# An adaLN block with lightning attention and an NVFP4 feed-forward: small inputs in one transfer, decay and mask work first on ScalarE, chunks 2 and 3 behind the value tiles, the gate row earlier, and GpSimd's parked low parts behind a split

## Chip, cores and metric

One NeuronCore of a Trainium2 chip runs the whole block in one launch. The metric is the device time of one execution in microseconds (us), as the median of several runs.

## What is computed

The input x has 2048 tokens of 512 features. The reference, cut to what matters:

```python
mod = (silu(c) @ wmod)                     # six rows of 512: sa, ca, ga, sb, cb, gb
ga, gb = guarded(ga), guarded(gb)          # sign times max(|.|, 0.25)
h = layernorm(x) * (1 + ca) + sa
qkv = h @ Wqkv + bqkv                      # 16 heads of 32
scores = (q k^T) * exp(-slope * (i - j)), i >= j, in blocks; state S carried with exp(-slope * block)
x = x + ga * ((o_intra + o_inter) @ Wout + bout)
h = layernorm(x) * (1 + cb) + sb
x = x + gb * (down @ (gelu(gate @ h) * (up @ h)))     # the three weights are 4-bit codes with scales
```

## The kernel before

The kernel is five hand-ordered instruction queues that meet in semaphores. Tokens go in 16 chunks of 128; two chunks make a unit of 256 columns for the q and k projections. fp32 operands are split in a high and a low float16 part, and each product is three matmuls (`three`, lines 1093 to 1097). The high part is cast by ScalarE, the low part is what is left, by VectorE or GpSimd.

**Opening.** SyncE issues the loads in the order of lines 274 to 317. Tiny inputs (c, slopes in two layouts, the q and k bias columns) come in seven transfers, of which six carry `in_small`. `mod_sum` (line 758) makes one row of the modulation as four VectorE instructions over 128x512; `mod_columns` and `mod_row_mm` (lines 1074, 1069) sum it over partitions on TensorE. `stats1`, `ln1_rstd`, `normalise1`, `ln1` (transposes), `modulate1` and `lo1` carry a chunk through the first layernorm on VectorE, GpSimd, VectorE, TensorE, ScalarE and VectorE; chunks 0 and 1 have a path of their own (lines 606 to 613, 909 to 912, 1145 to 1151). `wqkv_hi` and `wq_split` split a third of Wqkv each. `qk_tile` (line 1099) makes one of eight q and k tiles of a unit, `qk_out` brings it out of its bank on ScalarE and `split_qk` makes its low part (and, for q, the decayed q) on VectorE; four banks are in use, so tile i from 4 on waits for the split of tile i-4. `v_tile` and `v_out` do the values. The decay tables and the four masks are made by `decay_exp` (line 570), `mask_args` and `mask_cut` on GpSimd (lines 419 and 426) and `mask_exp` on ScalarE. `guard` makes the gate row ga.

**Slots.** Then each engine goes through `slot(n)` for n = 0 to 15: VectorE at line 942, ScalarE at 635, TensorE at 1225, GpSimd at 447. A slot holds the attention of chunk n, the output projection of chunk n-1, the second layernorm of chunk n-2, and the q, k and v tiles of the next unit: tiles 0 to 5 in an even slot, 6 and 7 and two value tiles in an odd one. In slot 0 GpSimd makes the low part of Wout (line 461, four instructions), behind `ln1_rstd(5)`, and VectorE makes the gated Wout (line 959) and the bias row (lines 961 to 966). `decayed_k`, the masked scores (line 950), `att_lo`, `residual` and `ln2_normalise` are VectorE's part of a slot.

**Parked units.** The first four weight units of the feed-forward are decoded early: in slots 5, 7, 9 and 11 VectorE decodes one (`pre_decode`), in the slots after these GpSimd adds (`pre_sums`) and ScalarE casts (`pre_hi`), and in slots 7, 9, 11 and 13 GpSimd takes the low part (`pre_lo`, line 410, two instructions over 128x896), before anything else of its slot. SyncE then stores both parts to HBM and loads them back when attention is over.

**Feed-forward.** After the slots each engine loops over 8 chunks of 512 hidden columns by 8 steps, with two levels of block products on TensorE (line 1283) that fill it.

Of the kernel before, what the change touches and what calls it, by code (L numbers as in the profile page):

```python
# [8 lines left out]
ALU = mybir.AluOpType  # L9
ACT = mybir.ActivationFunctionType  # L10

P = 128
N = 2048
D = 512
# [49 lines left out]
def adaln_block_kernel(nc, x, wmod, cond, wqkv, bqkv, bqk_cols, wout, bout, slopes, slopes_rg, codes, scales, w0, out):  # L64
    with ExitStack() as ctx:
# [3 lines left out]
        def sem(name):  # L69
# [8 lines left out]
        wm_in = [h2_f32[:, 8192 + j * 2048:8192 + (j + 1) * 2048].rearrange("p (k n) -> p k n", k=KT) for j in range(2)]  # L78
# [23 lines left out]
        colsum = [stage[:, j * D:(j + 1) * D] for j in range(2)]  # L102
# [39 lines left out]
        cT, ce, c1, sil = (small[:, 4 * j:4 * j + 4] for j in range(4))  # L142
        spart = small[:, 16:20]
        nsp = small[:, 20:24]
        bdec = small[:, 24:28]
        bqk = small[:, 28:36]
# [13 lines left out]
        slp = small[:, 76:92]  # L160
        tick, tick_x = small[:, 92:93], small[:, 93:94]
# [10 lines left out]
        in_small, in_wmod0, in_wmod1, in_wout = (  # L172
            sem(n) for n in ("in_small", "in_wmod0", "in_wmod1", "in_wout"))
        in_x = [sem(f"in_x{v}") for v in range(NU)]
        in_cond, in_rows = sem("in_cond"), sem("in_rows")
        in_wmod = [in_wmod0, in_wmod1]
# [13 lines left out]
        mask_arg, bias_done = sem("mask_arg"), sem("bias_done")  # L190
# [82 lines left out]
        def _(sp):  # L273
            sp.dma_start(cT, cond).then_inc(in_cond, 16)
            wm = wmod.rearrange("(k p) (s n) -> p k s n", p=P, s=6)

            def load_wmod(j):
                wait(sp, colsum_done, j - 1)
                sp.dma_start(wm_in[j % 2], wm[:, :, MODS.index(PIECES[j]), :]).then_inc(in_wmod[j % 2], 16)
# [30 lines left out]
            sp.dma_start(wo_in, wout.rearrange("(k p) n -> p k n", p=P)).then_inc(in_wout, 16)  # L310
# [46 lines left out]
        def _(pool):  # L357
# [61 lines left out]
            def mask_args(r):  # L419

                out_ = mask_r[:, r, :].rearrange("p (g i) -> p g i", g=KT)
                head = nsl.rearrange("p (g r) -> p g r", r=R)[:, :, r]
                TT(out_, difc.unsqueeze(1).to_broadcast([P, KT, C]), head.unsqueeze(2).to_broadcast([P, KT, C]),
                   ALU.mult).then_inc(mask_arg, 1)

# [21 lines left out]
            def slot(n):  # L447
# [4 lines left out]
                if not odd and 0 < pre <= GU:  # L452
                    pre_lo(pre - 1)
# [64 lines left out]
        def _(act):  # L518
            act.wait_ge(in_cond, 16)
# [39 lines left out]
            def wqkv_hi(j):  # L559
                act.wait_ge(in_wq[j], 16)  # L560
                for k in range(KT):
# [42 lines left out]

            wqkv_hi(0)
# [9 lines left out]
            act.wait_ge(in_small, 16 * 6)  # L615
            act.wait_ge(const_done, 1)
            for i in range(8):
                qk_out(0, i)
                if i == 0:
                    wqkv_hi(2)  # L620
                elif i == 1:
                    decay_exp()
                elif i == 2:
                    modulate1(2)
                    mask_exp(0)
                elif i == 3:
                    mask_exp(1)
                elif i == 4:
                    mask_exp(2)
                elif i == 5:  # L630
                    modulate1(3)
                    mask_exp(3)
            mod_rows(0)
# [93 lines left out]
        def _(dve):  # L727
# [24 lines left out]
            dve.wait_ge(in_cond, 16)  # L752
# [5 lines left out]
            def mod_sum(j):  # L758

                dve.wait_ge(in_wmod[j % 2], 16 * (j // 2 + 1))  # L760
                wait(dve, col_mm, (0, 0, 1, 2, 2, 3)[j])
                wait(dve, mod_mm, (0, 0, 0, 0, 1, 1)[j])
                w, t = wm_in[j % 2], colsum[j % 2]
                link0(V.tensor_scalar(t, w[:, 0, :], sil[:, 0:1], None, ALU.mult))
                for k in range(1, KT):
                    ins = V.scalar_tensor_tensor(t, w[:, k, :], sil[:, k:k + 1], t, ALU.mult, ALU.add)  # L766
                    if k < KT - 1:
                        link0(ins)
                ins.then_inc(colsum_done, 1)
# [127 lines left out]

            stats1(0, 2)
# [4 lines left out]
            wq_split(0, range(2))  # L903
            columns(0)
            wq_split(0, range(2, KT))
# [495 lines left out]
```

## Time and profile before

| | us |
|---|---|
| median of 3 runs | 1224.2 |
| lowest, highest | 1222.51, 1226.55 |
| the profiled execution | 1227.85 |
| its span in the profile | 1226.0 |
| TensorE busy in it | 1184.6 |

The span is the time from the first to the last instruction that the profiler saw in one execution; the execution's own time is 1.85 us more. All rows further down are of that execution, with times counted from the span's start. A group of instructions gives start, length, engine, line, operation, the tile written and those read, their shapes and the count; the square bracket says how long the engine stood idle before it and what ended that. Durations of neighbours overlap a little, since an instruction begins while the one ahead drains.

### The profile page before, as it was taken

The numbers are of one execution on the slowest core, as the hardware profiler recorded it, in microseconds if no ns is written. First come the engines' busy times: TensorE is split into PE (matmuls) and PEld (weight loads), VectorE is DVE, ScalarE is ACT, GpSimd is POOL, SyncE is SP. The second block draws the span as 40 slices with busy tenths as digits, with TensorE's granted clock in tenths as the row PEclk, the third lists the DMA queues.
The fourth block names the chain that finished last, engine by engine and source line by source line (L and its number), as shares of the span: only waits on it lengthen the run. The fifth ranks groups of instructions, "written<-read, shape, count | busy, mean of one in ns | idle before, by whom it ended". The sixth has DMA issues, their size and how long they took to land.

```text
span 1226.0 us, 26698 instructions
## 1 busy us (share of the span) xinstructions
PE 1184.6 (97%) x10638; PEld 862.1 (70%) x10638; DVE 929.8 (76%) x1400; ACT 590.7 (48%) x1083; POOL 345.0 (28%) x399
## 2 busy tenths in 40 slices
PE   4789999999999999999999999999999999999998
PEld 3557666666777777777777777777777777777775
DVE  6867888877788768857885786688668857885555
ACT  5535556554555445444544544455445444544433
POOL 2222255443244024303420441044024303420000
PEclk9989999999999999999999999999999999999999
DMA  9310111113111001101110111011001101100001
GB/s 333 132 35 3 36 50 49 49 49 139 35 35 36 18 18 35 34 18 36 35 36 1 35 34 35 18 35 34 20 18 34 34 18 31 38 0 1 35 34 69
DMA packets 26671, 53.24 MB, mean 43 GB/s; under 512 B 2512, under 2 KB 4560, under 8 KB 26320
## 3 DMA queue, kind: packets, MB, share of 16 engines
q1 hardware_dynamic: 26576, 51.93, 12.8%
q8 instruction: 65, 1.06, 0.4%
q14 instruction: 30, 0.25, 0.1%
HBM read 44.06 MB, written 7.86 MB: 42 GB/s over the span
## 4 chain that ended last, share of the span: by engine, by line
PE 87%; DVE 7%; ACT 2%; POOL 2%; issue 1%; DMA 0%; SPq 0%; POOLq 0%; ACTq 0%; DVEq 0%
PE banks L1283 47%; PE banks L1095 12%; PE banks L1097 12%; PE banks L1096 12%; DVE mp L950 1%; PE banks L1220 1%; PE banks L1214 1%; PE banks L1087 1%; DVE ht L803 1%; DVE h L816 1%; ACT banks L533 0%; DVE stage L766 0%; DVE wa L810 0%; PE banks L1082 0%; DVE wb L836 0%
## 5 line engine op out<-in xcount | busy, mean ns | idle before, releaser
L1283 PE MATMUL banks<-h,wa 128*128 (+1 forms) x2688 | 299.0, 273 | 0.2 <-DVE mp L1041 0.2
L1283 PE MATMUL banks<-h,wb 128*128 (+1 forms) x2688 | 298.7, 273 | 0.5 <-issue 0.5
L1283 PEld LDWEIGHTS banks<-h,wb 128*128 128x128 f16 x2688 | 262.9, 98 | 38.3 <-issue 1.5
L1283 PEld LDWEIGHTS banks<-h,wa 128*128 128x128 f16 x2688 | 263.0, 98 | 37.7 <-issue 0.7
L1029 DVE TENSOR_TENSOR banks<-banks,mp 128x512 f32<-128x512 f32 x64 | 44.7, 698 | 163.6 <-ACT mp L690 163.6
L1049 DVE TENSOR_TENSOR mp<-mp 128x512 f16<-128x512 f32 x128 | 152.9, 1220 | 3.3
L445 POOL TENSOR_TENSOR wb<-ht,wb 128x896 f16<-128x896 f32 (+1 forms) x48 | 85.1, 1792 | 137.6 <-ACT wb L603 137.6
L699 ACT ACTIVATE mp<-banks 128x512 f32<-128x512 f32 x128 | 70.9, 597 | 100.4 <-DVE banks L1031 100.4
L1034 DVE SCALAR_TENSOR_TENSOR mp<-mp,banks 128x512 f32<-128x512 f32 x128 | 82.3, 684 | 46.4 <-ACT mp L699 46.4
L399 POOL TENSOR_TENSOR ht<-ht 128x256 f32<-128x256 f32 x28 | 20.3, 726 | 305.0 <-DVE ht L878 305.0
L1095 PE MATMUL banks<-wa 128*128 128x256 f16 (+1 forms) x320 | 95.6, 299 | 8.6 <-DVE wb L836 6.2
L690 ACT COPY mp<-banks 128x512 f32<-128x512 f32 x64 | 37.5, 586 | 130.1 <-PE banks L1283 130.1
L716 ACT CAST mp<-mp 128x512 f16<-128x512 f32 x128 | 78.9, 617 | 41.6 <-DVE mp L1041 41.3
L445 POOL TENSOR_TENSOR wa<-ht,wa 128x896 f16<-128x896 f32 (+1 forms) x40 | 68.6, 1734 | 104.0 <-ACT wa L603 104.0
L1095 PE MATMUL banks<-wa,mp 128*128 128x512 f16 x256 | 97.0, 379 | 0.0
L1096 PE MATMUL banks<-wa,mp 128*128 128x512 f16 x256 | 97.0, 379 | 0.0
L1097 PE MATMUL banks<-wa,mp 128*128 128x512 f16 x256 | 97.0, 379 | 0.0
L1095 PE MATMUL banks<-wb,mp 128*128 128x512 f16 x256 | 97.0, 379 | 0.0
L1096 PE MATMUL banks<-wb,mp 128*128 128x512 f16 x256 | 97.0, 379 | 0.0
L1097 PE MATMUL banks<-wb,mp 128*128 128x512 f16 x256 | 97.0, 379 | 0.0
L1096 PE MATMUL banks<-wa 128*128 128x256 f16 (+1 forms) x320 | 95.3, 298 | 0.0
L1097 PE MATMUL banks<-wa 128*128 128x256 f16 (+1 forms) x320 | 95.3, 298 | 0.0
(165 smaller groups left out, 1835.2 us busy)
## 6 DMA issues: line engine op xcount, KB each, us to landing
stage<-codes SPq DMA_DIRECT2D x48, 256.0 KB
stage<-scales SPq DMA_DIRECT2D x48, 256.0 KB
h<-wmod SPq DMA_DIRECT2D x6, 1024.0 KB, 7.5
xs<-x SPq DMA_DIRECT2D x8, 512.0 KB, 7.9
out<-xs SPq DMA_DIRECT2D x16, 256.0 KB, 2.2
wa<-w SPq DMA_DIRECT2D x2, 1792.0 KB, 7.6
h<-wqkv SPq DMA_DIRECT2D x3, 1024.0 KB, 10.7
w<-wb SPq DMA_DIRECT2D x4, 448.0 KB, 2.9
```

Source lines behind the costliest of these rows:

```text
L399: TT(s3, a11, a21, ALU.subtract)
L445: TT(lo, unit_f32(wf, i, part), hi, ALU.subtract).then_inc(wlo_done, 1)
L690: nc.scalar.copy(V_sb, B[2]).then_inc(V_saved, 1)
L699: nc.scalar.activation(halves(T[b]), gate_of[b], ACT.Square, scale=1.0 / W_SCALE).then_inc(sq_done, 1)
L716: nc.scalar.copy(zhl[:, j % 2, b, 0, :].rearrange("p (q h u) -> p h q u", q=GC, h=2), T[b].rearrange("p (h q u) -> p h q u", h=2, q=GC)).t ...
L1029: V.tensor_tensor(B[3], B[3], V_sb, ALU.add).then_inc(V_added, 1)
L1034: V.scalar_tensor_tensor(halves(T[b]), halves(T[b]), 1.0 / GELU_B, gate_of[b], ALU.add, ALU.mult).then_inc(u_done, 1)
L1049: V.tensor_tensor(zhl[:, j % 2, b, 1, :].rearrange("p (q h u) -> p h q u", q=GC, h=2), T[b].rearrange("p (h q u) -> p h q u", h=2, q=GC), ...
L1095: T_.matmul(out_, whi, mhi, start=start, stop=False)
L1096: T_.matmul(out_, whi, mlo, start=False, stop=False)
L1097: return T_.matmul(out_, wlo, mhi, start=False, stop=stop)
L1283: ins = T_.matmul(out_, w[ws], h[hs], start=start and m == 0 and th == 0 and k == 0, stop=False, skip_group_check=True)
```

## The change

- Host side, c, the slopes (in both layouts) and the bias columns are put in one array `cols` of 128x32, and one transfer at the head of SyncE's queue brings it. The seven small transfers and `in_small`, `in_cond` go.
- A third buffer for the modulation weights: piece 2 is loaded ahead of the second third of Wqkv, without a wait; the third third of Wqkv, then x unit 1, Wout and the two bias rows follow. `colsum` has a place for each of four sums, so waits for reuse go.
- The negated slopes are made ahead of the silu on VectorE. ScalarE makes the decay tables and all four masks before it touches Wqkv. A mask is now four activations over 128x128 with the slope as the scale, straight from the distances; GpSimd's `mask_args` goes. GpSimd cuts masks 0 and 1 after the second third of Wqkv is split, and masks 2 and 3 after `ln1_rstd(2, 2)`. The state's decay table is one VectorE instruction near the start in place of four later on.
- VectorE: piece 2 of the modulation is summed in two halves ahead of and behind the first low parts; the last third of Wqkv is split one tile at a time between the q and k splits; `stats1(2, 2)`, `normalise1(2)` and `(3)` come after the splits 4 to 6; `lo1(2)`, `stats1(4)`, `lo1(3)` and `normalise1(4)` come after the gate row, between and behind the value tiles.
- TensorE: the transposes of chunks 2 and 3 stand behind value tiles 0 and 1, and the matmul of the gate row behind q tile 3. ScalarE's copy of the gate row stands behind `qk_out(0, 3)`, and `modulate1(2)` and `(3)` behind all eight tiles.
- VectorE in slot 0: `att_lo(0)` and the splits 0 to 3 of unit 1 now stand ahead of the bias row, the splits 4 and 5 behind it, and `stats1(5)` and `normalise1(5)` behind those.
- GpSimd waits in slots 7, 9, 11 and 13 for split 3 of the unit whose first tiles were made one slot earlier, before `pre_lo`.

```diff
@@ SyncE @@
-            sp.dma_start(cT, cond).then_inc(in_cond, 16)
+            sp.dma_start(cols_in, cols).then_inc(in_cols, 16)
...
-                wait(sp, colsum_done, j - 1)
-                sp.dma_start(wm_in[j % 2], wm[:, :, MODS.index(PIECES[j]), :]).then_inc(in_wmod[j % 2], 16)
+                wait(sp, colsum_done, j - 2)
+                sp.dma_start(wm_in[j % 3], wm[:, :, MODS.index(PIECES[j]), :]).then_inc(in_wmod[j % 3], 16)
...
             load_wq(0)
+            load_wmod(2)
             load_wq(1)
+            load_wq(2)
             load_x(1)
-            for r in range(R):
-                sp.dma_start(spart[HD * r:HD * r + HD, :],
-                             slopes_rg[r:r + 1, :].to_broadcast([HD, KT])).then_inc(in_small, 16)
-            row = slopes.rearrange("(a n) -> a n", a=1)
-            sp.dma_start(slp, row.to_broadcast([P, H])).then_inc(in_small, 16)
-            sp.dma_start(bqk, bqk_cols).then_inc(in_small, 16)
-            load_wq(2)
-            load_wmod(2)
+            sp.dma_start(wo_in, wout.rearrange("(k p) n -> p k n", p=P)).then_inc(in_wout, 16)
@@ GpSimd, slot(n) @@
                 if not odd and 0 < pre <= GU:
+                    pool.wait_ge(qk_lo, (n // 2 + 1) * 8 + KT)
                     pre_lo(pre - 1)
@@ GpSimd, opening @@
-            for r in range(R):
-                mask_args(r)
+            pool.wait_ge(wq_lo, 2 * KT)
+            for r in range(2):
+                mask_cut(r)
             ln1_rstd(2, 2)
-            for r in range(R):
+            for r in range(2, R):
                 mask_cut(r)
@@ ScalarE @@
-                act.wait_ge(mask_arg, r + 1)
-                nc.scalar.activation(mask_r[:, r, :], mask_r[:, r, :], ACT.Exp).then_inc(exp_done, 1)
+                for g in range(KT):
+                    ins = nc.scalar.activation(mask_r[:, r, g * C:(g + 1) * C], difc, ACT.Exp,
+                                               scale=nsl[:, g * R + r:g * R + r + 1])
+                ins.then_inc(exp_done, 1)
...
+            act.wait_ge(const_done, 1)
+            decay_exp()
+            for r in range(R):
+                mask_exp(r)
             wqkv_hi(0)
@@ VectorE, opening, new order @@
+            V.tensor_tensor(sdec[:, :].rearrange("p (g d) -> p g d", g=KT), ones[:, :].rearrange("p (g d) -> p g d", g=KT),
+                            bdec.unsqueeze(2).to_broadcast([P, KT, HD]), ALU.mult).then_inc(sdec_done, 1)
...
+            wq_split(0)
             columns(0)
+            mod_sum(2, range(2))
...
+            mod_sum(2, range(2, KT))
             wq_split(1)
             dve.wait_ge(exp_done, 6)
             split_qk(0, 0)
+            wq_split(2, range(1))
+            split_qk(0, 1)
+            wq_split(2, range(1, 2))
+            split_qk(0, 2)
+            wq_split(2, range(2, 3))
+            split_qk(0, 3)
+            wq_split(2, range(3, KT))
+            split_qk(0, 4)
+            stats1(2, 2)
+            split_qk(0, 5)
+            split_qk(0, 6)
             normalise1(2)
             normalise1(3)
...
             split_qk(0, 7)
             dve.wait_ge(mod_row, 1)
             guard(ga_bc, ht2[0], ht2[1])
+            dve.wait_ge(in_rows, 32)
             v_out(0)
+            lo1(2)
+            stats1(4)
             v_out(1)
+            lo1(3)
+            normalise1(4)
@@ VectorE, slot 0, behind the gated Wout @@
+                    att_lo(0)
+                    for i in range(KT):
+                        split_qk(1, i)
                     V.tensor_tensor(bga, bga, ga_bc, ALU.mult).then_inc(gates_done, 1)
...
+                    for i in range(KT, 6):
+                        split_qk(1, i)
@@ TensorE, opening @@
-                if i == 2:
-                    pe.wait_ge(col_done, 1)
-                    ln1(2)
-                if i == 5:
-                    pe.wait_ge(hlo_done[0], 1)
-                    ln1(3)
-            mod_row_mm(0)
+                if i == 3:
+                    mod_row_mm(0)
...
             v_tile(0)
+            pe.wait_ge(col_done, 1)
+            ln1(2)
             pe.wait_ge(qk_lo, 6)
             v_tile(1)
+            pe.wait_ge(hlo_done[0], 1)
+            ln1(3)
```

## Rows read from the trace of the kernel before

**Rows 1.** The page's busy times.

```profile
PE 1184.6 (97%) x10638; PEld 862.1 (70%) x10638; DVE 929.8 (76%) x1400; ACT 590.7 (48%) x1083; POOL 345.0 (28%) x399
```

**Rows 2.** Windows: stretch, length, busy us of PE, PEld, DVE, ACT, POOL, PEclk, DMA, GB/s.

```profile
14.60:53.30 38.70, 27.64 (x263) 19.11 (x262) 30.92 (x63) 22.49 (x56) 12.01 (x12) 0.96 0.71 250
53.30:69.65 16.35, 10.98 (x164) 9.36 (x164) 13.74 (x29) 9.77 (x23) 6.26 (x8) 0.97 0.01 1
60.00:80.00 20.00, 14.70 (x212) 9.66 (x213) 14.89 (x30) 5.13 (x13) 7.52 (x12) 0.83 0.17 53
```

**Rows 3.** TensorE's waits between 90 and 290 us: us in total, times, longest.

```profile
PE banks L1095 <- DVE wb L836: 4.3, 5, 1.2
```

**Rows 4.** TensorE's timeline in slot 6, at tile 4.

```profile
167.40 0.28 PE L1095 MATMUL banks<-wa 128*128 128x256 f16 x1 [1.22 <-DVE wb L836]
```

**Rows 5.** VectorE's timeline in slot 4 and in slot 6.

```profile
128.53 0.55 DVE L803 TENSOR_SCALAR ht<-xs,small 128x512 f32<-128x512 f32 x1 [0.72 <-POOL small L385]
129.60 1.08 DVE L816 TENSOR_TENSOR h<-hc,h 128x896 f16<-128x896 f32 x1
...
161.90 2.09 DVE L803 TENSOR_SCALAR ht<-xs,small 128x512 f32<-128x512 f32 x1 [0.72 <-POOL small L385]
...
164.51 2.17 DVE L816 TENSOR_TENSOR h<-hc,h 128x896 f16<-128x896 f32 x1
```

**Rows 6.** GpSimd's timeline, start of slot 6's token sums, and slot 7's parked unit.

```profile
140.77 0.45 POOL L391 TENSOR_TENSOR hc<-hc 128x128 f32<-128x128 f32 x1 [12.27 <-ACT hc L547]
...
161.83 3.91 POOL L416 TENSOR_TENSOR h<-h,wb 128x896 f16<-128x896 f32 x2
```

**Rows 7.** ScalarE's timeline in the opening.

```profile
13.49 2.19 ACT L562 ACTIVATE wa<-h 128x512 f16<-128x512 f32 x4 [10.86 <-DMA h<-wqkv]
...
26.78 1.26 ACT L575 ACTIVATE qdec<-mp,small 128x128 f32<-128x128 f32 x4
```

**Rows 8.** VectorE's timeline in the opening.

```profile
5.34 1.28 DVE L783 BATCH_NORM_STATS2 small<-xs 128x6 f32<-128x512 f32 x2 [2.03 <-DMA xs<-x]
...
28.08 0.42 DVE L832 TENSOR_TENSOR ht<-banks,qdec 128x256 f32<-128x256 f32 x1 [2.54 <-ACT qdec L575]
...
34.77 2.61 DVE L926 TENSOR_SCALAR sdec<-ones,small 128x32 f32<-128x32 f32 x4
...
51.02 2.29 DVE L950 TENSOR_TENSOR mp<-banks,mp 128x2048 f32<-128x2048 f32 x1 [0.39 <-PE banks L1097]
```

**Rows 9.** Two VectorE lines, whole span: ns min/median/max, first and last start in us.

```profile
L766 DVE SCALAR_TENSOR_TENSOR stage<-h,small,stage x18: 750/752/1631, 9.6 to 117.9; 128x512 f32<-128x512 f32 x18
...
L822 DVE SCALAR_TENSOR_TENSOR wa<-h,wa x12: 679/681/952, 14.6 to 32.8; 128x512 f16<-128x512 f32 x12
```

**Rows 10.** GpSimd's timeline in the opening and in slot 0.

```profile
38.62 1.39 POOL L430 TENSOR_TENSOR mp<-mp 128x512 f32<-128x512 f32 x1 [1.57 <-ACT mp L568]
...
59.39 4.67 POOL L461 TENSOR_TENSOR wb<-h,wb 128x512 f16<-128x512 f32 x4
```

**Rows 11.** VectorE's timeline from slot 0 into slot 1.

```profile
53.23 2.49 DVE L959 SCALAR_TENSOR_TENSOR h<-h,wa 128x512 f32<-128x512 f32 x4
...
59.45 1.37 DVE L796 TENSOR_SCALAR ht<-xs,small 128x512 f32<-128x512 f32 x1 [1.00 <-POOL small L379]
...
66.20 0.48 DVE L764 TENSOR_SCALAR stage<-h,small 128x512 f32<-128x512 f32 x1
...
68.95 0.68 DVE L894 TENSOR_TENSOR kd<-banks,kdec 128x512 f32<-128x512 f32 x1
```

**Rows 12.** ScalarE's timeline in slot 0.

```profile
56.44 0.60 ACT L580 ACTIVATE att_hl<-banks 128x512 f16<-128x512 f32 x1
```

**Rows 13.** TensorE's timeline: tiles 4 and 5 of unit 1, and slot 1's projection.

```profile
62.14 0.28 PE L1095 MATMUL banks<-wa 128*128 128x256 f16 x1 [2.34 <-DVE wb L836]
...
64.77 0.60 PE L1087 MATMUL banks<-ident,ht 128*128 128x128 f32 x4
...
69.85 0.58 PE L1127 MATMUL banks<-wa,halves 128*128 128x512 f16 x1 [2.64 <-issue]
```

More of the change, by code:

```diff
@@ L61, with adaln_block_kernel @@
 GELU_B = 0.044715
-def adaln_block_kernel(nc, x, wmod, cond, wqkv, bqkv, bqk_cols, wout, bout, slopes, slopes_rg, codes, scales, w0, out):
+def adaln_block_kernel(nc, x, wmod, cols, wqkv, bqkv, wout, bout, codes, scales, w0, out):
     with ExitStack() as ctx:
@@ L77, in adaln_block_kernel @@
         wo_in = h2_f32[:, 6144:8192].rearrange("p (k n) -> p k n", k=KT)
-        wm_in = [h2_f32[:, 8192 + j * 2048:8192 + (j + 1) * 2048].rearrange("p (k n) -> p k n", k=KT) for j in range(2)]
+        wm_in = [h2_f32[:, 8192 + j * 2048:8192 + (j + 1) * 2048].rearrange("p (k n) -> p k n", k=KT) for j in range(3)]
         h2_last = (NT - 1) * H_TILE
@@ L101, in adaln_block_kernel @@
         scl = [stage[:, i * 1024 + D:(i + 1) * 1024] for i in range(2)]
-        colsum = [stage[:, j * D:(j + 1) * D] for j in range(2)]
+        colsum = [stage[:, j * D:(j + 1) * D] for j in (0, 1, 2, 3, 0, 1)]
         idxi = stage[:, 1024:1024 + P].bitcast(I32)
@@ L141, in adaln_block_kernel @@
         small = sb("small", [P, 144])
-        cT, ce, c1, sil = (small[:, 4 * j:4 * j + 4] for j in range(4))
-        spart = small[:, 16:20]
+        ce, c1, sil = (small[:, 4 * j:4 * j + 4] for j in range(1, 4))
         nsp = small[:, 20:24]
         bdec = small[:, 24:28]
-        bqk = small[:, 28:36]
+        cols_in = small[:, 64:96]
+        cT, spart = cols_in[:, 0:4], cols_in[:, 4:8]
+        bqk, slp = cols_in[:, 8:16], cols_in[:, 16:32]
         nsl = small[:, 36:52]
@@ L159, in adaln_block_kernel @@
         rs = small[:, 63:64]
-        slp = small[:, 76:92]
-        tick, tick_x = small[:, 92:93], small[:, 93:94]
+        tick, tick_x = small[:, 0:1], small[:, 1:2]
         ints = sb("ints", [P, 1], I32)
@@ L557, in hi2, with wqkv_hi @@
                 nc.scalar.copy(h2_out(m, 0), hc_in(m)).then_inc(hhi_done[1], 1)
-            def wqkv_hi(j):
+            def wqkv_hi(j, tiles=range(KT)):
                 act.wait_ge(in_wq[j], 16)
-                for k in range(KT):
+                for k in tiles:
                     nc.scalar.activation(wqkv_hl[:, j, 0, k, :], wq_in[j][:, k, :], ACT.Copy,
@@ L756, in _, with mod_sum @@
             V.tensor_tensor(sil, cT, ce, ALU.mult).then_inc(silu_done, 1)
[L758 to L766, printed above, removed]
+            def mod_sum(j, tiles=range(KT)):
+                dve.wait_ge(in_wmod[j % 3], 16 * (j // 3 + 1))
+                if j > 3:
+                    dve.wait_ge(col_mm, j - 3)
+                w, t = wm_in[j % 3], colsum[j]
+                for k in tiles:
+                    if k == 0:
+                        ins = V.tensor_scalar(t, w[:, 0, :], sil[:, 0:1], None, ALU.mult)
+                    else:
+                        ins = V.scalar_tensor_tensor(t, w[:, k, :], sil[:, k:k + 1], t, ALU.mult, ALU.add)
                     if k < KT - 1:
                         link0(ins)
-                ins.then_inc(colsum_done, 1)
+                    else:
+                        ins.then_inc(colsum_done, 1)
             def columns(ln):
@@ L912, in _ @@
                                 ALU.subtract).then_inc(hlo_first, 1)
-            stats1(2, 2)
+            mod_sum(2, range(2, KT))
             wq_split(1)
@@ L916, in _ @@
             split_qk(0, 0)
+            wq_split(2, range(1))
[9 more added lines that the diff above has]
+            split_qk(0, 6)
             normalise1(2)
             normalise1(3)
-            split_qk(0, 1)
-            wq_split(2, range(2))
-            split_qk(0, 2)
-            wq_split(2, range(2, KT))
-            split_qk(0, 3)
-            lo1(2)
-            for g in range(KT):
-                ins = V.tensor_scalar(sdec[:, g * HD:(g + 1) * HD], ones[:, 0:HD], bdec[:, g:g + 1], None, ALU.mult)
-            ins.then_inc(sdec_done, 1)
-            split_qk(0, 4)
-            mod_sum(2)
-            split_qk(0, 5)
-            stats1(4)
-            lo1(3)
-            split_qk(0, 6)
             split_qk(0, 7)
-            normalise1(4)
-            dve.wait_ge(in_rows, 32)
             dve.wait_ge(mod_row, 1)
             guard(ga_bc, ht2[0], ht2[1])
+            dve.wait_ge(in_rows, 32)
             v_out(0)
+            lo1(2)
+            stats1(4)
             v_out(1)
+            lo1(3)
+            normalise1(4)
             def slot(n):
@@ L974, in slot @@
                     ln2_normalise(n - 1)
-                att_lo(n)
+                if n > 0:
+                    att_lo(n)
                 if n == 5:
```

69 lines of the change are left out of this document (26 added, 43 removed).

## The prediction

> **What bounds the kernel now.** I start with the busy times: TensorE works 1184.6 of 1226.0 us, so no other engine's work matters by itself, only what keeps TensorE waiting [rows 1]. The windows then say where it waits. TensorE is full in the feed-forward and nearly full from 80 us on; in 60 to 80 us it works only 14.70 us, and at a mean granted clock of 0.83 [rows 2]. So two places can pay: the stretch up to the output projection of slot 1, which begins at 69.85 us behind 2.64 us of idle time [rows 13], and small stalls inside the slots. What is gained ahead of 69.85 us goes through to the end, because from there TensorE has its whole order of work ready, and the parts around it hang on it.
>
> TensorE's waits between 90 and 290 us name the second place: 4.3 us in five waits, the longest 1.2, on VectorE's low part of a q or k tile [rows 3]. The timeline puts one at tile 4 of slot 6 [rows 4]; tile 4 needs the bank of tile 0, which is free once its low part is made. Slots 8 and 10 show the same 1.22, slot 12 shows 0.18, and the fifth wait, 0.5 us at slot 13's scores, is of another kind. VectorE's timeline gives the reason. In slot 4 the second normalisation takes 0.55 and the low part of h2 takes 1.08; in slot 6 the same two take 2.09 and 2.17 [rows 5]. GpSimd is in its two instructions of a parked low part from 161.83, for 3.91 us, across both [rows 6]. VectorE does not run slowly there, it stands until a GpSimd instruction ends.
>
> **The change, part by part.**
>
> *GpSimd's wait.* It moves the parked low part of slots 7, 9, 11 and 13 behind split 3, when VectorE's next work reads its data from PSUM banks. VectorE gets back (2.09 - 0.55) + (2.17 - 1.08) = 2.6 us ahead of the splits [rows 5], more than the 1.22 that tile 4 waits [rows 4]. So the stalls go whole: 3 x 1.22 + 0.18 = **3.85 us**. Queued behind the waiting instruction are GpSimd's token sums. In slot 5 GpSimd stands idle for 12.27 us before them, until 140.77 [rows 6]. Split 3 of slot 4 ends near 129.60 + 1.0 + 4 tiles of 1.31 = 135.9 (a tile is half of 64.77 - 62.14 [rows 13]); 3.9 us more is 139.8, so 1.0 us of cover is left. If it went, token sums and ScalarE's `hi2` would be late next. The store to HBM starts some 6 us later, and the next unit needs it two slots on.
>
> *Inputs.* Six of seven tiny issues go. The first transfer carries 16 KB for 2 KB, in as many pieces; VectorE now waits for it before anything, but the first x lands only at 5.34 [rows 8], and that covers it. Piece 2 of the modulation, 1 MB, goes ahead of the second third of Wqkv. Three transfers of 1 MB land between 5.34 and 13.49 [rows 7, 8], so 2.7 us each: the two thirds come by 18.9 and 21.6, x unit 1 by 23.0. ScalarE comes to the second third only behind the eight instructions for chunks 0 and 1, which follow the first third of 13.49 and the columns. The cost is nothing, covered by ScalarE's earlier work and, for x, by the later place of `stats1(2, 2)`.
>
> *Decay and masks.* Four table activations of 128x128 take 1.26 [rows 7]; with sixteen for the masks that makes 6.3 us, ended by about 10 us. ScalarE is idle for 10.86 us until 13.49 [rows 7], and this hides it. In return VectorE no longer stands for 2.54 us before its first split [rows 8], GpSimd's four products go, and so does `sdec`'s block of 2.61 us, of which some 0.65 is work.
>
> *VectorE's opening.* It bounds this stretch. Let P be the end of slot 0's masked scores, 53.31 us now [rows 8]. From 14.60 to P VectorE is busy for 30.92 us [rows 2]. Of this it was blocked for 2.0 us in `sdec` [rows 8], for 0.88 in one instruction of `mod_sum(2)` (1.631 where the median is 0.752) and for 0.27 in one split of Wqkv (0.952 for 0.681) [rows 9]; 0.9 more (`sdec`, the constants) now lies ahead of it. That leaves 26.9 us. I put back these waits: 1.2 for ScalarE's pace in the first low parts; 1.0 at two splits of Wqkv beside masks 0 and 1; 0.35 for the reciprocal roots; 2.1 at `normalise1(2)` and `(3)`, since GpSimd starts on masks 2 and 3 (1.39 each [rows 10]) in the instant in which it has released them; 1.5 at `lo1(3)`, whose chain (four transposes, 0.60 [rows 13]; four activations as in [rows 7]; a cast as long as 0.60 [rows 12]) is covered by only two instructions now that it stands behind value tile 1; 0.35 for small gaps. Sum 6.5. P = 14.6 + 26.9 + 6.5 = **48.0**, 5.3 us earlier. Bounds for what the two pairs of masks cost VectorE: nothing, or four whole instructions, 5.6 us, against my 3.1.
>
> The Trainium skill, in SBUF — State Buffer, section Who interferes with whom, says that a VectorE instruction with two inputs in SBUF and a GpSimd one that reads SBUF lock each other out for a whole instruction. By that rule the splits of Wqkv pay as I have it. If the one split at 0.952 were chance [rows 9], P would be 1.0 earlier.
>
> *Slot 0.* Here the change has a price. Let S be the start of slot 1's projection, 69.85. It waits for `decayed_k(1)`, which ends at 69.63 [rows 11]. From P on VectorE is busy for 13.74 us of 16.35 [rows 2], 0.8 of it blocked in a normalisation of 1.37 beside GpSimd's low part of Wout [rows 11]; so 12.9 is work. In the new order `att_lo(0)` comes right behind the gated Wout, which ends at 55.7 [rows 11], but ScalarE has its high part only at 57.04 [rows 12]: 1.4 idle. The splits 0 to 3 then follow TensorE's tiles: 1.0 idle. `stats1(5)` comes behind all six splits and the bias row, at P + 10.7 in place of P + 4.2. GpSimd's queue has its reciprocal root ahead of the four instructions for Wout, 4.67 us [rows 10], so these move to P + 12.6. VectorE waits 1.0 for the root, is blocked 0.8 in `normalise1(5)`, and then comes to `mod_sum(3)`, which used to start at 66.20, long after GpSimd was done [rows 11]. Now its four instructions meet the rest of GpSimd's. The nearest row is the same line beside a mask cut of 1.39 us: 0.88 lost for one [rows 9, 10]; `sdec` shows that the engines then take turns, each VectorE instruction behind one of GpSimd's. Three turns at 1.15 less the overlap, and a short one: 3.3 us. Bounds: nothing, or 4.67. So S = P + 12.9 + 1.4 + 1.0 + 1.0 + 0.8 + 3.3 + 0.3 = P + 20.7, where it was P + 16.5. The opening gives 5.3, slot 0 takes 4.2: S = 68.7, a gain of **1.15 us**.
>
> *Clock.* The projection of slot 1 now starts after TensorE's idle time, and the mean granted clock of 0.83 in its 20 us [rows 2] means that a third of them ran at the lower of the two levels, 1.2 GHz. With tile 5 ended near P + 9 and S at P + 20.7, TensorE idles for some 9 us, so it starts at the lower level again. I take the same cost, no difference.
>
> **Sum.** 3.85 + 1.15 = 5.0 us. Against the profiled execution's own 1227.85 this gives 1222.85. That execution lies 3.65 above the median of 1224.2, so against the median I forecast **1219.2**. A difference under about 0.3%, 3.7 us, can't be told from none with this kernel.
>
> **Rivals.**
>
> *The opening's gain stays (20%).* `mod_sum(3)` is not held in slot 0. For it: the 0.88 is a single instruction of 18. Against it: the three others in [rows 5, 11]. S = 48.0 + 17.4 = 65.4, total 4.45 + 3.85 = 8.3: **1215.9**.
>
> *Cold tiles in slot 0 (22%).* From the end of value tile 1 to P TensorE has only some 4 us of work in 9. Its clock may fall there, as it does ahead of the projection of slot 1 [rows 2, 13], and the tiles 0 to 3 of unit 1, on which the splits wait, then take double: 1.3 to 5 us for one to four tiles. S = 70 to 73.7, total 3.7 to 0: 1220.5 to 1224.2, in the middle **1222.2**.
>
> *The parked wait doesn't do what it says (6%).* Tile 4 would be held by something else, ScalarE's pace in the first place. In slot 4, with the same order and without GpSimd, it isn't. 1224.2 - 1.15 = **1223.0**.
>
> *GpSimd late in four slots (4%), slower.* Place: slots 7, 9, 11, 13, behind the new wait. The parked low part ends later than ScalarE's modulation, token sums wait, then `hi2`, and behind it in ScalarE's queue `att_hi` and the next tiles. Price: all that is beyond the 1.0 us of cover, four times. It decides for slower by over 0.3% from 2.2 us in each slot beyond the cover, (5.0 + 3.7) / 4; with 2.3 it gives **1228.4**. Against it: an instruction of the pair lasts 1.95 even while it contends [rows 6].
>
> **Numbers.** The forecast has 48%, with its own range of 1217 to 1221.5. Below 1220.5 lie most of it (36), the first rival (20) and a little of the second (2): faster 0.58. Slower is the last rival and the far end of cold tiles together with a worse lock: 0.06. Same: 0.36. The range goes from 1215.0, the first rival with cheaper masks, to 1224.3, cold tiles in full.
>
> **What would show it.** Right: no wait of 1.22 at tile 4 in slots 6, 8 and 10, the second normalisation at 0.55 and the low part at 1.08 there, GpSimd's pair beside VectorE's split 4; P at 48; `normalise1(2)` or `(3)` over 1 us; `mod_sum(3)` over 5 us in place of 2.8; S at 68.7, TensorE idle for about 9 us before it. Wrong: `mod_sum(3)` in 2.8 us, S near 65, or tiles 0 to 3 of unit 1 at 2.6 us each.

## The result and the profile after

| | before | after |
|---|---|---|
| median of 20 runs, us | 1225.18 | 1221.32 |
| lowest, highest | 1222.51, 1227.27 | 1219.67, 1223.55 |
| the profiled execution | 1227.85 | 1221.19 |
| its span | 1226.0 | 1219.0 |

The ratio is 0.9969, with a 95% interval of 0.9962 to 0.9976: 3.8 us less, just over the 3.7 us that were called the bound of what can be told. The forecast was 5.0 less. The two profiled executions differ by 6.7 us, far more than the medians: the one of before, 1227.85, lies above all twenty of its timed runs. That gap turned out to be the main thing to explain.

The page's head and its clock row (tenths of full speed in 40 slices):

```profile
span 1219.0 us, 26696 instructions
...
PEclk9989999999999999999999999999999999999999
```

TensorE's waits between 90 and 285 us. The 4.3 us in five waits of [rows 3] are one of 0.5, the one at slot 13's scores:

```profile
PE banks L1195 <- DVE wa L799: 2.0, 11, 0.2
PE banks L1089 <- DVE wb L825: 0.5, 1, 0.5
```

VectorE's timeline in slot 6, to be laid beside [rows 5]: the second normalisation (now line 792) and the low part of h2 (805) are back at the lengths of slot 4.

```profile
159.79 0.55 DVE L792 TENSOR_SCALAR ht<-xs,small 128x512 f32<-128x512 f32 x1 [0.71 <-POOL small L379]
...
160.85 1.08 DVE L805 TENSOR_TENSOR h<-hc,h 128x896 f16<-128x896 f32 x1
```

GpSimd's timeline behind them: the parked pair starts after split 3, and the token sums still wait for ScalarE, 1.50 us later, so the cover held (1.0 us was forecast).

```profile
165.84 3.74 POOL L410 TENSOR_TENSOR h<-h,wb 128x896 f16<-128x896 f32 x2 [6.09 <-DVE wb L825]
171.07 0.46 POOL L385 TENSOR_TENSOR hc<-hc 128x128 f32<-128x128 f32 x1 [1.50 <-ACT hc L536]
```

ScalarE's timeline in the opening: sixteen mask activations end at 8.91 us, and 4.44 us of its idle time are left.

```profile
4.15 4.76 ACT L557 ACTIVATE mp<-mp,small 128x128 f32<-128x128 f32 x16
13.35 2.19 ACT L551 ACTIVATE wa<-h 128x512 f16<-128x512 f32 x4 [4.44 <-DMA h<-wqkv]
```

VectorE's timeline from the splits of Wqkv (line 811) to `decayed_k(1)` (883):

```profile
25.68 1.37 DVE L811 SCALAR_TENSOR_TENSOR wa<-h,wa 128x512 f16<-128x512 f32 x1
...
27.64 1.09 DVE L811 SCALAR_TENSOR_TENSOR wa<-h,wa 128x512 f16<-128x512 f32 x1
...
34.22 2.89 DVE L785 TENSOR_SCALAR ht<-xs,small 128x512 f32<-128x512 f32 x2 [0.48 <-POOL small L373]
...
45.30 2.28 DVE L938 TENSOR_TENSOR mp<-banks,mp 128x2048 f32<-128x2048 f32 x1
...
51.33 0.69 DVE L837 SCALAR_TENSOR_TENSOR att_hl<-banks,att_hl 128x512 f16<-128x512 f32 x1 [1.35 <-ACT att_hl L571]
...
60.87 1.37 DVE L785 TENSOR_SCALAR ht<-xs,small 128x512 f32<-128x512 f32 x1 [1.00 <-POOL small L373]
62.16 1.37 DVE L752 TENSOR_SCALAR stage<-h,small 128x512 f32<-128x512 f32 x1
63.56 3.94 DVE L754 SCALAR_TENSOR_TENSOR stage<-h,small,stage 128x512 f32<-128x512 f32 x3
67.43 0.68 DVE L883 TENSOR_TENSOR kd<-banks,kdec 128x512 f32<-128x512 f32 x1
```

P, the end of the masked scores, is 45.30 + 2.28 = 47.58. The splits of Wqkv beside the mask cuts lose 0.69 and 0.41 against their 0.68; `normalise1(2)` and `(3)` take 2.89 where a pair takes 1.0. `mod_sum(3)` goes from 62.16 to 67.50, 5.3 us. GpSimd's low parts of Wout, on the other side of it:

```profile
60.80 5.29 POOL L449 TENSOR_TENSOR wb<-h,wb 128x512 f16<-128x512 f32 x4
```

TensorE's timeline at the projection of slot 1 (S) and at the state update that follows it (U, below). [rows 13] had S at 69.85 behind 2.64 us:

```profile
68.32 0.58 PE L1121 MATMUL banks<-wa,halves 128*128 128x512 f16 x1 [8.34 <-issue]
...
73.49 0.46 PE L1195 MATMUL banks<-wb,kd 128*32 128x32 f32 x32
```

The windows for the 20 us of [rows 2] show what TensorE pays: a mean clock of 0.74, where the first profile of before had 0.83.

```profile
60.00:80.00 20.00, 11.68 (x144) 7.28 (x145) 14.28 (x20) 2.32 (x6) 10.23 (x14) 0.74 0.00 1
```

### The profile page after: what moved, and what is told of

It reads as the page before. It is cut to its first block, busy times and chain, and to the rows that moved or that the text cites. A ratio compares the mean times of both kernels' runs of the same rounds, so it can differ in the third digit from the quotient of the medians.

```text
span 1219.0 us, 26696 instructions
## 1 busy us (share of the span) xinstructions
PE 1183.7 (97%) x10638; PEld 863.1 (71%) x10638; DVE 923.5 (76%) x1397; ACT 593.8 (49%) x1095; POOL 340.4 (28%) x395
## 2 busy tenths in 40 slices
DMA packets 26200, 53.31 MB, mean 44 GB/s; under 512 B 2032, under 2 KB 4080, under 8 KB 25840
## 3 DMA queue, kind: packets, MB, share of 16 engines
q1 hardware_dynamic: 26096, 51.93, 12.7%
q8 instruction: 65, 1.06, 0.3%
## 4 chain that ended last, share of the span: by engine, by line
PE 90%; DVE 6%; ACT 1%; POOL 1%; issue 1%; POOLq 0%; DVEq 0%; ACTq 0%
PE banks L1276 48%; PE banks L1089 13%; PE banks L1091 12%; PE banks L1090 12%; DVE mp L938 2%; PE banks L1207 1%; PE banks L1213 1%; PE banks L1081 1%; DVE wa L799 1%; PE banks L1195 1%; DVE wa L811 0%; POOL wb L449 0%; PE banks L1076 0%; PE banks L1168 0%; DVE wb L825 0%
## 6 DMA issues: line engine op xcount, KB each, us to landing
xs<-x SPq DMA_DIRECT2D x8, 512.0 KB, 12.7
```

## The experiments

Three names are used: P and S as in the prediction, and U, the start of the 32 matmuls of slot 1's state update, which come right behind the projection. Behind U all kernels are ordered alike, but for GpSimd's wait and for the three kernels that move `mod_sum(3)` into slot 1, so U carries what the clock did to the projection too. Ratios are to the kernel before on the same chip, with 95% intervals; differences in us are the ratio's of 1225.

### The wait alone, and all but the wait

The wait alone, in the kernel before:

```diff
                 if not odd and 0 < pre <= GU:
+                    pool.wait_ge(qk_lo, (n // 2 + 1) * 8 + KT)
                     pre_lo(pre - 1)
```

> The kernel before with nothing but GpSimd's wait ahead of the parked low parts. My account: the four stalls at tile 4 of slots 6, 8, 10 and 12 go and nothing else moves, so 3.85 us less than before (ratio 0.9969), S stays at 69.85 us, and no token sum is late. Rival A (the two parts of the change add up only in one trace, the wait is worth half because something else holds tile 4): 1 to 2 us less. Rival B (the opening and slot 0 give nothing at all): this kernel is as fast as the full change, 3.9 us less, which the first account also allows within 1.2 us; the next three runs tell these apart.

And the changed kernel without it:

```diff
                 if not odd and 0 < pre <= GU:
-                    pool.wait_ge(qk_lo, (n // 2 + 1) * 8 + KT)
                     pre_lo(pre - 1)
```

> The changed kernel without GpSimd's wait. My account: the stalls of 1.22 us at tile 4 come back in slots 6, 8 and 10 and the normalisation there takes 2.09 us again; it is 1 to 1.5 us faster than before (ratio 0.999), 3.9 slower than the changed kernel. Rival B: no difference from before (ratio 1.000 within 0.0005).

The wait alone gives 1220.34, ratio 0.9955 (0.9938 to 0.9972): 5.5 us less, as much as the whole change or more. The changed kernel without it takes 1226.6, ratio 1.0013 (1.0002 to 1.0024): 1.6 us more than before, where my sum had 1.15 less. The first expectation, a ratio of 0.9969, is still inside its interval, though the middle came out 1.7 us beyond it. The second missed: the time has the other sign. TensorE's waits with the wait alone, 90 to 285 us:

```profile
PE banks L1203 <- DVE wa L811: 2.0, 11, 0.2
PE banks L1096 <- DVE wb L837: 0.5, 1, 0.5
```

The stalls are gone here as in the changed kernel. Their worth can be read from the start of the state update of slot 4 to that of slot 14: 162.9 us in the profile of before and in the changed kernel without the wait, 158.3 with the wait alone and in the changed kernel. TensorE's timeline has these starts, of before and then of the changed kernel:

```profile
125.00 0.46 PE L1202 MATMUL banks<-wb,kd 128*32 128x32 f32 x32 [0.15 <-DVE wa L810]
...
287.93 0.46 PE L1202 MATMUL banks<-wb,kd 128*32 128x32 f32 x32
```

```profile
123.02 0.46 PE L1195 MATMUL banks<-wb,kd 128*32 128x32 f32 x32 [0.15 <-DVE wa L799]
...
281.30 0.46 PE L1195 MATMUL banks<-wb,kd 128*32 128x32 f32 x32
```

The wait is worth 4.65 us, not 3.85. So Rival B comes near for the total: opening and slot 0 give nothing, or cost a little.

### The kernel before, looked at again

> The kernel before once more, for a second profile and the spread of its executions. The kernel with GpSimd's wait alone came out 5.3 us faster and the change without it 1.2 slower than before, where my sum had 3.85 and 1.15 faster. Account 1 (the profiled execution of before was an unlucky one): the clock stays at the lower level for 3.4 us instead of 6.8 in this profile, state update 1 starts near 74 us in place of 75.5, and the span is 1224 to 1225. Account 2 (nothing of the kind, the spread lies outside the opening): the same times at state update 1 as in the first profile within 0.3 us.

> The kernel before in a third profile. If the lower clock falls on different places from one execution to the next, the stretch of 3.4 or 6.8 us lies elsewhere again, and state update 1 starts anywhere from 72.5 to 75.5 us; if it is tied to the program, it starts at 74.3 within 0.3 us.

The medians of before_again agree with before (ratio 1.0007, 0.9995 to 1.002). S and U in its profile and in the third one; the last row is the third one's windows for the 20 us of [rows 2]:

```profile
69.74 0.38 PE L1127 MATMUL banks<-wa,halves 128*128 128x512 f16 x1 [2.63 <-issue]
...
74.32 0.46 PE L1202 MATMUL banks<-wb,kd 128*32 128x32 f32 x32
```

```profile
66.90 0.38 PE L1127 MATMUL banks<-wa,halves 128*128 128x512 f16 x1 [2.67 <-issue]
...
69.79 0.46 PE L1202 MATMUL banks<-wb,kd 128*32 128x32 f32 x32
```

```profile
60.00:80.00 20.00, 16.81 (x239) 11.61 (x238) 15.42 (x31) 6.12 (x15) 4.47 (x9) 1.00 0.16 54
```

The same program has U at 75.47, 74.32 and 69.79 us in three executions. In the third the clock stays at the upper level from 60 to 80 us, and the projection takes 2.9 us where it took 5.6 and 4.6. Its span of 1220.1 is 5.9 below the first profile's. So neither account of the first expectation is enough (the profile came 0.5 us from Account 1's U), and the expectation's "anywhere from 72.5 to 75.5" was still too narrow. With the masked scores' ends:

| kernel | P | S | S - P | U | U - S |
|---|---|---|---|---|---|
| before, first profile | 53.31 | 69.85 | 16.5 | 75.47 | 5.6 |
| before, again | 51.58 | 69.74 | 18.2 | 74.32 | 4.6 |
| before with the wait alone | 51.30 | 69.36 | 18.1 | 73.94 | 4.6 |
| before, third | 50.34 | 66.90 | 16.6 | 69.79 | 2.9 |
| changed | 47.58 | 68.32 | 20.7 | 73.49 | 5.2 |
| changed, without the wait | 47.54 | 68.03 | 20.5 | 72.99 | 5.0 |

Four profiles of the old opening have U at 73.4 in the mean, two of the new one at 73.2.

Of the 5.7 us between U in the first and in the third profile of before, 2.7 lie in the projection, none in S - P, and 3.0 in P. VectorE's timelines of the two show what P's part is made of; the first one's `sdec` is in [rows 8]:

```profile
49.35 0.69 DVE L864 SCALAR_TENSOR_TENSOR wb<-banks,bv_bc 128x512 f32<-128x512 f32 x1 [1.90 <-PE banks L1097]
```

```profile
34.84 1.04 DVE L926 TENSOR_SCALAR sdec<-ones,small 128x32 f32<-128x32 f32 x4
...
46.37 0.69 DVE L864 SCALAR_TENSOR_TENSOR wb<-banks,bv_bc 128x512 f32<-128x512 f32 x1 [0.83 <-PE banks L1097]
```

The block of `sdec` takes 2.61 us in the first profile, where GpSimd cuts three masks without a pause from 32.80 to 37.05, and 1.04 in the third, where it pauses from 35.42 to 36.48; that is 1.6 us. The wait for value tile 1 is 1.90 in place of 0.83, 1.1 us more, with a mean clock of 0.50 from 42 to 44 us in the first profile and 1.00 in the third. So about half of P's spread is the lock between VectorE and GpSimd and not the clock. The new opening has neither: P is 47.3 to 47.6 in all seven profiles that have it without further change.

### What holds S in the changed kernel

Four kernels alter slot 0 of the changed one.

stats_early puts `stats1(5)` ahead of `att_lo(0)`:

```diff
+                    stats1(5)
                     att_lo(0)
                     for i in range(KT):
                         split_qk(1, i)
...
-                if n + 5 < NCH:
+                if 0 < n < NCH - 5:
                     stats1(n + 5)
```

> The changed kernel with one move: stats1(5) in slot 0 stands ahead of att_lo(0), where VectorE idles for 1.35 us, so GpSimd's low parts of Wout run beside the splits, which read PSUM, and are done before mod_sum(3). My account (the lock and the late root cost slot 0 some 5 us): mod_sum(3) takes 2.8 us in place of 5.3, the wait of 1.0 us for the root and the 0.8 in normalise1(5) go, S moves from 68.3 to about 62.5, and TensorE may keep its full clock: 5 to 7.5 us less than the changed kernel, 9 to 11 less than before. Rival C (S is held by ScalarE and TensorE's tiles, not by the lock): under 2 us less than the changed kernel.

1216.48, ratio 0.9933 (0.9915 to 0.995); against the changed kernel's 0.9969 that is 4.4 us less. S and U:

```profile
63.30 0.59 PE L1122 MATMUL banks<-wa,halves 128*128 128x512 f16 x1 [3.09 <-issue]
...
67.55 0.46 PE L1196 MATMUL banks<-wb,kd 128*32 128x32 f32 x32
```

S moved by 5.0 of the 5.8 us expected, and the clock was still down in the projection: U is 4.25 behind S. The total came in 0.6 under the range that I gave. Rival C is out.

old_slot0 has VectorE's slot 0 in the order of before:

```diff
-                    att_lo(0)
-                    for i in range(KT):
-                        split_qk(1, i)
                     V.tensor_tensor(bga, bga, ga_bc, ALU.mult).then_inc(gates_done, 1)
...
-                    for i in range(KT, 6):
-                        split_qk(1, i)
...
-                if n > 0:
-                    att_lo(n)
+                att_lo(n)
...
-                if 0 < n < NCH - 2:
+                if n < NCH - 2:
```

> The changed kernel with slot 0 of VectorE in the order of before (bias row, stats1(5), normalise1(5), att_lo(0), six splits). My account (the opening gave 5.7 us and the new order of slot 0 took 4.2 back): S comes 16.5 us after the masked scores of slot 0 end at 47.6, so near 64.1, 4.2 us earlier than in the changed kernel; time 3 to 5 us less than the changed kernel. Rival D (the new order is needed since tile 4 would wait for split 0): S at 68 or later, no gain over the changed kernel.

1216.52, ratio 0.9934 (0.9917 to 0.9951), 4.3 us less than the changed kernel. S at 63.83 stands against 64.1 expected, and here the clock stays up:

```profile
63.83 0.38 PE L1115 MATMUL banks<-wa,halves 128*128 128x512 f16 x1 [2.64 <-issue]
...
66.72 0.46 PE L1189 MATMUL banks<-wb,kd 128*32 128x32 f32 x32
```

So the new opening with the old slot 0 does bring a gain, and the new slot 0 takes it all back. In numbers: this kernel is 8.1 us below before, and without the 4.65 of the wait that leaves 3.4 for the opening, where 5.3 was forecast; the new order of slot 0 costs 4.3, where 4.2 was forecast. Both are differences of ratios, good to some 2 us. Rival D is out.

mod_late has `mod_sum(3)` in slot 1, behind `stats1(6)`:

```diff
+                if n == 1:
+                    mod_sum(3)
                 if n > 0:
                     residual(n - 1)
...
-                if n in (0, 1, 3):
+                if n in (1, 3):
                     mod_sum((3, 4, 0, 5)[n])
```

> The changed kernel with mod_sum(3) alone moved from the end of slot 0 to slot 1, behind stats1(6), where GpSimd is idle. My account (its 5.3 us are 2.8 of work and 2.5 of waiting for GpSimd): it takes 2.8 us there, decayed_k(1) comes at 62.8, and S is then held by GpSimd's last low part of Wout, near 65.7, so 2.6 us earlier; total 2 to 3.5 us less than the changed kernel. Rival (the lock is not what makes it long, its operands are): it takes over 4 us in slot 1 too, and the time is the changed kernel's within 1 us.

1218.4, ratio 0.9953 (0.9937 to 0.9969), 2.0 us less than the changed kernel. VectorE's timeline has `mod_sum(3)` in 2.9 us, so the lock made it long and not its operands; TensorE's names the next one in line, as expected:

```profile
66.39 0.45 DVE L752 TENSOR_SCALAR stage<-h,small 128x512 f32<-128x512 f32 x1
66.88 2.40 DVE L754 SCALAR_TENSOR_TENSOR stage<-h,small,stage 128x512 f32<-128x512 f32 x3
```

```profile
65.56 0.61 PE L1123 MATMUL banks<-wa,halves 128*128 128x512 f16 x1 [5.56 <-POOL wb L449]
...
70.65 0.46 PE L1197 MATMUL banks<-wb,kd 128*32 128x32 f32 x32
```

S - P is 18.2 in place of 20.7: the held `mod_sum(3)` is worth 2.5 us, and GpSimd's late start stands right behind it.

slot0_new is a third order of slot 0 behind the gated Wout, with the bias row ahead of `att_lo(0)` and `mod_sum(3)` in slot 1 as in mod_late:

```diff
+                    stats1(5)
+                    V.tensor_tensor(bga, bga, ga_bc, ALU.mult).then_inc(gates_done, 1)
...
                     att_lo(0)
-                    for i in range(KT):
+                    for i in range(5):
                         split_qk(1, i)
-                    V.tensor_tensor(bga, bga, ga_bc, ALU.mult).then_inc(gates_done, 1)
...
-                    for i in range(KT, 6):
-                        split_qk(1, i)
+                    normalise1(5)
+                    split_qk(1, 5)
```

> The changed kernel with a third order of slot 0: stats1(5) and the bias row stand in the gap before att_lo(0), then splits 0 to 4, normalise1(5), split 5, and mod_sum(3) goes to slot 1. My account: nothing of VectorE then meets GpSimd's low parts of Wout, S comes 11 to 12 us after the masked scores, near 59, TensorE idles for under 1.5 us before it and keeps its full clock: 9 to 12 us less than the changed kernel, near 1211. Rival (residual(0) and what follows it in slot 1 come 3 us late and stop TensorE there): 5 to 7 us less, no better than the order of before in slot 0.

1211.58 (1210.56 to 1212.3), ratio 0.9896 (0.9881 to 0.9912): 12.7 us less than before and 8.9 less than the changed kernel. It is faster than either of the two orders, and 0.1 us short of the 9 that were the least expected. TensorE stands 1.06 us behind read-out 1. The row names `stage`: it waits for `mod_sum(3)` itself, which starts only at 63.19, and not for `residual(0)`.

```profile
59.42 0.39 PE L1124 MATMUL banks<-wa,halves 128*128 128x512 f16 x1
...
62.60 0.46 PE L1198 MATMUL banks<-wb,kd 128*32 128x32 f32 x32 [0.20 <-DVE wa L799]
...
66.13 1.10 PE L1079 MATMUL banks<-ones,stage 128*128 128x1 f32 x8 [1.06 <-DVE stage L754]
```

### The mask cuts

```diff
-            for r in range(2):
-                mask_cut(r)
-            ln1_rstd(2, 2)
-            for r in range(2, R):
+            for r in range(R):
                 mask_cut(r)
+            ln1_rstd(2, 2)
```

> The changed kernel with masks 2 and 3 cut right behind 0 and 1, ahead of ln1_rstd(2, 2). My account (normalise1(2) and (3) take 2.89 us in place of 1.0 because of the cuts): they take 1.0 again, two more splits of Wqkv are held by 0.4 to 0.7 each, the masked scores end 0.7 to 1.2 us earlier, and so does S: 0.5 to 1.5 us less than the changed kernel. Rival (lo1 and ScalarE's modulation hold the end of the opening): no difference at the masked scores.

1220.62, ratio 0.9966 (0.9954 to 0.9979), which can't be told from the changed kernel, nor from the 0.5 us less that was the least expected. VectorE's timeline shows what was expected, two normalisations in 1.00 and P at 46.47, 1.1 us earlier:

```profile
35.00 1.00 DVE L783 TENSOR_SCALAR ht<-xs,small 128x512 f32<-128x512 f32 x2 [0.51 <-POOL small L373]
...
44.19 2.28 DVE L936 TENSOR_TENSOR mp<-banks,mp 128x2048 f32<-128x2048 f32 x1
```

But S came later, not earlier, in TensorE's timeline:

```profile
69.25 0.58 PE L1119 MATMUL banks<-wa,halves 128*128 128x512 f16 x1 [8.34 <-issue]
...
73.91 0.46 PE L1193 MATMUL banks<-wb,kd 128*32 128x32 f32 x32
```

In this execution the mean clock of 48 to 60 us is 0.82, where the changed kernel's is 0.96: the tiles of unit 1 ran partly at 1.2 GHz, and the splits with them. That is the second rival of the prediction. This execution took 1222.48 us, the slowest of this kernel's seven (the fastest took 1218.7), so it shows what can happen and not how often.

```profile
48.00:60.00 12.00, 11.24 (x96) 8.90 (x84) 7.07 (x17) 7.86 (x20) 0.00 (x0) 0.82 0.00 1
```

### The clock by itself

Extra matmuls stand ahead of the waits for slot 1's projection, 34 in the changed kernel and 11 in the one before:

```diff
+                        for _ in range(34):
+                            T_.matmul(B[7], ident16[:, :], wqkv_hl[:, 2, 0, 0, :], start=True, stop=True)
                         pe.wait_ge(wo_lo, KT)
```

> The changed kernel with 34 extra matmuls of 512 columns into a free bank, 7.3 us of work at the upper clock level, in TensorE's 8.3 us of idle time before the projection of slot 1; they compute nothing that is used. Account 1 (the idle time of 8.3 us puts every execution at 1.2 GHz when the projection starts): S stays at 68.3, state update 1 follows it by 2.9 us in place of 5.2, and the time is 1.5 to 2.5 us less than the changed kernel's, with a smaller spread. Account 2 (the clock costs nothing here because slot 1 waits for VectorE anyway): no difference within 0.5 us.

> The kernel before with 11 such matmuls, 2.4 us, in its 2.6 us of idle time at the same place. Account 1 (in before the lower level falls on the projection in some executions only, by where the idle time happens to lie): 0.5 to 1.8 us less than before, less than what the same filling gives the changed kernel. Account 2 (it falls on it in every execution, as in the two profiles): 2.0 to 2.8 us less, the same as in the changed kernel.

The changed kernel, filled: 1218.65 (1217.72 to 1220.08), ratio 0.9938 (0.9925 to 0.9952), 3.8 less than without. The kernel before, filled: 1223.76, ratio 0.9974 (0.9963 to 0.9985), 3.2 less. TensorE's timeline of the first, then of the second:

```profile
61.79 7.51 PE L1235 MATMUL banks<-wa,ident 128*128 128x512 f16 x34
70.21 0.38 PE L1121 MATMUL banks<-wa,halves 128*128 128x512 f16 x1 [0.91 <-issue]
...
73.11 0.46 PE L1195 MATMUL banks<-wb,kd 128*32 128x32 f32 x32
```

```profile
69.48 0.38 PE L1127 MATMUL banks<-wa,halves 128*128 128x512 f16 x1 [0.16 <-issue]
...
72.37 0.46 PE L1202 MATMUL banks<-wb,kd 128*32 128x32 f32 x32
```

In both the projection takes 2.9 us, the length at the upper level. Both gains are above what I expected, and the two don't differ by more than their intervals, so this pair does not show that before loses less often at this place. Nor do they measure the projection's clock alone: from the state update of slot 14 to the end of the span the two filled kernels take 936.9 and 937.3 us, the other twelve profiles 937.7 to 938.7. Why some 0.8 us goes there stays open. In the profile of the filled changed kernel S is at 70.21, because here too the clock was down in the tiles before (0.77 in 48 to 60 us).

### Both together

The third order of slot 0, the four cuts in a row as above, and `mod_sum(3)` cut in two:

```diff
                 if n == 1:
-                    mod_sum(3)
+                    mod_sum(3, range(2))
...
                 if n > 0:
                     att_lo(n)
+                if n == 1:
+                    mod_sum(3, range(2, KT))
```

> The third order of slot 0 (which gave 1211.6 us), with masks 2 and 3 cut right behind 0 and 1, and with mod_sum(3) in slot 1 split in two halves, ahead of residual(0) and behind att_lo(1). The idle time of 1.06 us at 65 us should go, since residual(0) comes 1.5 us earlier, and the masked scores of slot 0 end 1 us earlier: 1 to 2 us less than that kernel, near 1210. Rival: the earlier end of the masked scores is eaten by TensorE's lower clock in slot 0, as with the earlier cut alone: 0 to 1 us less.

1216.88, ratio 0.9923 (0.9909 to 0.9938), which is 3.3 us more than slot0_new's ratio gives. A miss. I had taken the 1.06 us of slot0_new for a wait on `residual(0)`. TensorE's next work behind read-out 1 are the columns of `mod_sum(3)`, and the second half of that sum, behind `residual(0)`, the second normalisation and `att_lo(1)`, starts only at 67.19 us, when in slot0_new the whole sum was done at 66.08:

```profile
68.77 0.37 PE L1079 MATMUL banks<-ones,stage 128*128 128x1 f32 x1 [4.84 <-DVE stage L752]
```

The mean clock is 0.50 from 68 to 72 us behind this idle time. The state update of slot 2 starts at 87.25 us, in slot0_new at 81.76.

## Why the forecast came out near, and where it was wrong

**The stalls** (3.85): mechanism right, size short. The four stalls went whole. I took the idle time of 1.22 us from [rows 4]; that column counts from the modelled end of the last matmul, 0.27 us after its start, where the next would have come after 0.11. Each stall therefore costs 1.38, the four together 4.5, and from slot 4 to slot 14 the wait gives 4.65. The fifth wait, 0.5 us at slot 13's scores, is of another kind, as the prediction said, and stayed.

**Inputs, decay and masks**: as forecast. The first split starts at 25.01 in place of 28.08, nothing behind the first third of Wqkv waited for a load, ScalarE was done with the masks by 8.9.

**The opening to P and slot 0 from P to S**: the walk met the changed kernel's profile closely. P 48.0 forecast, 47.58 found; the Wqkv splits 1.0, found 1.1; the normalisations 2.1 with their cuts, found 1.9; S - P 20.7 and 20.7; `mod_sum(3)` over 5 us, found 5.3; idle time near 9 us, found 8.34. The exact 20.7 has some luck in it. The term of 3.3 us for `mod_sum(3)` came out at 2.5, by mod_late, and VectorE's idle time between the splits at 1.4 in place of 1.0. The SBUF — State Buffer page of the Trainium skill, section Who interferes with whom, has a VectorE instruction with two SBUF inputs and a GpSimd one that reads SBUF exclude each other; the splits at 1.37 and 1.09 beside the cuts agree. *The opening's gain stays* is excluded by that profile.

**The term of 1.15 us**: wrong, and this is the step that failed. It compared a walk for the changed kernel with S = 69.85 and P = 53.31 of one profile. Three further profiles of the same opening have P from 50.3 to 51.6 and S from 66.9 to 69.7. Against these three the opening gives P 2.8 to 4.0 us, not 5.3, and old_slot0 has it at 3.4. The part that was too large is what was read as blocked or idle in one execution: the 2.0 us in `sdec` are 0.4 in the third profile. Slot 0's price of 4.2 held, with 4.3 by old_slot0. Measured, opening and slot 0 together cost 1.6 us (0.2 to 2.9), in place of giving 1.15.

**The clock** ("I take the same cost, no difference"): it holds against the first profile, 5.6 us for the projection there and 5.2 in the changed kernel, and is wrong as a rule for all executions. With the old opening the projection of slot 1 took 5.6, 4.6, 4.6 and 2.9 us; in the four kernels that have the changed one's long idle time unfilled (changed, without the wait, mod_late, cuts_early) it took 5.2, 5.0, 5.1 and 4.7, never 2.9. Behind old_slot0's gap of 2.6 us it took 2.9, behind stats_early's of 3.1 it took 4.2. A gap of 2.6 us left the clock up twice in five, one of 5.6 to 8.3 never in four; that is all that these ten profiles show. The mean clock of a whole span points the same way: it is 0.993 or 0.994 in all 32 executions of the changed kernel with and without the wait, and 0.996 or more in 49 of the 62 executions of the one before that ran beside the experiments. But it counts idle time too: in the changed kernel it is 0.67 from 60 to 68 us, where TensorE does nothing. That the clock makes up the rest of the 1.6 us is argued from this, not shown: the pair of filled kernels was to show it and didn't.

The total is near because the two errors have opposite signs: 0.8 short on the stalls, 2.8 too much on the rest. *Cold tiles* does occur, in the kernel before too: its second profile has a clock of 0.79 in 60 to 68 us, and S - P is 18.2 there. *The wait doesn't do what it says* and *GpSimd late* are excluded, the first by the wait alone, the second by the 1.50 us of cover left in slot 7, and the same 1.50 in slots 9 and 11.

## What to carry to other kernels

A walk through a queue is as good as the profile that it starts from. Where one program's executions spread by 5 us, as here, two things in the profile of before can be luck: stretches at the lower clock, and blocks in which an engine stands behind another one on the same lock. Price the stretch without them too, or take a second profile first.

When an instruction moves earlier or later in a queue, ask what the other engine on the same lock then does beside it. Here the whole gain of a better opening was lost in slot 0: four sums came beside four low parts, which was worth 2.5 us by S, and these low parts started so late that TensorE would have waited for them next. A third order of the same work was 8.9 us faster. And before filling a gap, read on what the engine waits there: half a sum, moved behind what was taken for the cause, stopped TensorE for 4.84 us.

## What was not expected of the hardware

The clock falls at different places in executions of one program: with the kernel before, the mean clock of 60 to 80 us was 0.83 in one profile and 1.00 in another. Their spans differ by 5.9 us, of which 2.7 are the projection and about 1 a value tile at the lower clock; 1.6 are the block of `sdec` beside GpSimd. The kernel slot0_new, which keeps TensorE busy there, spreads over 1.7 us in five runs, before over 4.8 us in its twenty.

An execution's own time is more than its span by 1.8 us in all profiles of the old opening and in both_new, and by 2.1 to 2.2 us in the others. It is 0.4 us of the 1.6 us; why, stays open.
